# Moving the latent product, the normalised rows and the value copies within the first half of a decoder kernel

## The chip, the cores and the metric

The kernel runs on one core of a Trainium2 chip. The metric is the time of one execution in microseconds on the device. Five engines take part: TensorE (PE; its weight loads are listed as PEld), VectorE (DVE), ScalarE (ACT), GpSimd (POOL) and SyncE (SP), whose queue issues most transfers. Each engine works through its own instructions in a fixed order and waits on semaphores.

## The reference

The reference is one decoder layer for 16 sequences (batches) of 128 tokens of width 256: a causal self attention through a 64-wide latent and a 32-wide compressed space, a causal grouped attention over a context, and a mixture of 32 experts, of which each token takes up to 8.

```python
# x, ctx: (16, 128, 256)
x = x + latent_attention(layernorm(x))     # latent product, compress, layernorm, q, k, v, rotary,
                                           # causal softmax, back to 256
q = (layernorm(x) @ w_q.T).reshape(B, S, 8, 4, 8)          # 8 groups of 4 heads of 8
k, v = ctx @ w_k.T, ctx @ w_v.T                            # one key and value per group
x = x + (causal_softmax(q @ k / sqrt(8)) @ v) @ w_o.T + b_o
h = layernorm(x)
probs = softmax(h @ gate.T)                                # 32 experts
top8 of probs, renormalised; kept while the running sum is below 0.8
x = x + sum over kept experts of weight * down(silu(g) * u)   # g, u from gate_up
```

## The kernel before

The first half works on one batch of 128 tokens after another, as a software pipeline: while one batch is in its first attention, the one before it is in the scores of its second attention, and those two and three batches back are in the output product, the router and the scatter. In the second half, blocks of 128 rows sorted by expert are read back, multiplied and scattered, and then summed for each token. The change lies in the first half alone.

The work of a batch `b` is cut into named steps, one function for each engine that takes part. The order in which an engine takes the steps is written out by hand: the table `AT` (lines 54 to 70) gives each step of each engine a planned time, to which `PERIOD` is added for each batch; `when` also reads `SOON` (from batch 13) and `END` (batch 15); `ORDER` sorts by that time. The planned times decide the order and nothing else: no engine waits for a time.

The steps that matter here, for batch `b`:

- `r4` (PE product 128x32, DVE statistics, POOL root), `r5` (DVE `chat`), `r6` (PE transposes it, DVE scales it to `chT`), `r7` (PE: the product `chT` by `wqkv_sb`, 160 columns; DVE: two products with cos and sin; POOL: their sum `qk`; ACT: the copy `v_sb`), `r8` (PE transposes `qk`, ACT copies `qkT`), `r9` (PE scores and mask, DVE row maximum), `r10` (ACT exponential), `r11` and `r12` (PE transpose and value product, ACT copies `probT` and `oT_sb`), `r13` (PE product with `wback`, DVE `x1` and its statistics): the first attention.
- `r15`, `r16` (query product), `r17` and `r17b` (PE turns the two halves of the queries, ACT copies each to `Q2`), `kv` (PE keys and values from the context; ACT copies the keys' high part to `kN` and the values to `va` and `vaL`; DVE computes the keys' low part, `klo`), `kT` (PE turns the keys, ACT makes eight copies to `KA`), `mx0` to `mx5` (PE scores, DVE maxima into `NM`, lines 789 and 791), `c` (PE turns the maxima, ACT copies them), `sm`, `s0` to `s5` (scores again, ACT exponentials), `pv0`, `pv1`, `vt`, `oT`, `wo`: the second attention.
- `n3` (DVE: normalised rows into `rowb`, line 815 through the helper at 695), `xT`, `lg`, `g1` to `g13` (router steps on DVE: `g5` starts the running sum and adds the selection to the total, `g6` to `g8` are running sums, `g9` to `g13` end in the weights `ce`), `rk` and `po` (the row's place in its expert's list: `pt`, its eight largest and `idx`), `sc0` to `sc6` (POOL scatters the row to seven experts).

The scores of a use of the ring of five PSUM banks may be overwritten when the reader named in `READ` (line 100) has signalled. On SP, `n3` of batch 1 stores one block of pad rows to `rows` and waits for POOL's `pad` before it; the other steps of that queue are the loads `ldx` (x and its transpose, released by `x1` of two batches back), `ldc` (context) and the weights.

The old order of a period on PE is `r4`, `r13` of the batch before, `sm` to `s4`, `r15`, `s5`, `r6`, `xT`, `pv0`, `r16`, `lg`, `pv1`, `r7`, `r17`, `kv`, `vt`, `rk`, `r8`, `r17b`, `r9`, `mx0`, `mx1`, `oT`, `mx2`, `r11`, `mx3`, `kT`, `mx4`, `r12`, `mx5`, `wo`, `c`.

Of the kernel before, what the change touches and what calls it, by code (L numbers as in the profile page):

```python
# [30 lines left out]
SEEN = 13  # L31
# [20 lines left out]

PERIOD = 18.74
AT = {
# [3 lines left out]
           "vt": 43.5, "oT": 46.6, "wo": 50.8, "xT": 56.9, "lg": 58.0, "rk": 62.9, "la1": 74.5 + (SEEN - 1) * PERIOD,  # L58
           "la2": 80 + (SEEN - 1) * PERIOD, "la3": 87.8 + (SEEN - 1) * PERIOD},
# [6 lines left out]
           "po": 62.9, "g7": 64, "g8": 73.7, "g9": 74.2, "g10": 75.2, "g11": 75.4, "g12": 75.6, "g13": 75.8, "la1": 77.4 + (SEEN - 1) * PERIOD,  # L66
           "la2": 83 + (SEEN - 1) * PERIOD, "la3": 88.2 + (SEEN - 1) * PERIOD},
    "POOL": {"r1": -12, "r4": -2.2, "r7": 3.9, "r13": 17.4, "kL": 29.5, "r17": 46.3, "wo": 51.5, "xT": 60, "sc0": 74.6, "sc1": 77.4, "sc2": 80.5,
           "sc3": 82.6, "sc4": 84.5, "sc5": 86.4, "sc6": 87.7},
    "SP": {"ldx": -6.0, "ldc": -2.0, "n3": 42.5, **{f"w{n}": 25.0 + 12.0 * n for n in range(10)}}}  # L70
ONCE = {"mi", "mk", "wqs", "wqc", "la1", "la2", "la3"} | {f"w{n}" for n in range(10)}
PAIR0, PAIR = 47.1, 3.2
SOON = {"g7": (0, -1.2, 0), **{f"g{n}": (-6, -10.6, -12.5) for n in range(8, 14)}, **{f"sc{k}": (-5, -9.26 + 1.1 * k - (0, 2.8, 5.9, 8, 9.9, 11.8, 13.1)[k], -11 + 1.1 * k - (0, 2.8, 5.9, 8, 9.9, 11.8, 13.1)[k]) for k in range(SENT)}}
END = {
    "PE": {"oT": 46.9, "wo": 50.1, "xT": 53.3, "lg": 56.5, "rk": 59.7},
    "ACT": {"oT": 47.3, "xT": 53.6, "g1": 57},
    "DVE": {"wo": 50.6, "n3": 52.2, "g1": 56.9, "g2": 57.9, "g3": 58, "g4": 58.1, "g5": 58.2, "po": 60.3, "g6": 61, "g7": 61.1},
    "POOL": {"r17": 28.5, "wo": 48.4}}
PAIRS = {
    "PE": {"T0": 41.5, "T1": 41.6, "G0": 45.2, **{f"P{q}": PAIR0 + PAIR * q for q in range(EARLY)}, "cn": 59.8, "pk": 63},  # L80
# [7 lines left out]
def when(engine, step, at, b):  # L88
    if b == NB - 1 and step in END.get(engine, {}):
        at = END[engine][step]  # L90
    elif b >= SEEN and step in SOON:
        at += SOON[step][b - SEEN]
    return at + PERIOD * b
# [3 lines left out]
                                          + [(at + PERIOD * (NB - 1), s, 0) for s, at in PAIRS[e].items()])] for e, steps in AT.items()}  # L97
ENDING = [(s, NB - 1) for s in ("oT", "wo", "xT", "lg", "rk")]

READ = {"kv": ("klo", 1), "kT": ("KA", 1), **{f"mx{u}": ("rmax", u + 1) for u in range(6)}, "c": ("Q3c", 2),  # L100
        **{f"s{i}": ("e", i + 1) for i in range(6)}, "vt": ("on", 1),
        "oT": ("oT2_sb", 1), "wo": ("x2", 1), "xT": ("xT_sb", 1), "lg": ("eall", 1), "rk": ("pt", 1),
        "la1": ("grp", 2), "la2": ("cums", 1), "la3": ("lists", 2)}
USES = [(s, b) for s, b in ORDER["PE"] if s in READ and (s, b) not in ENDING]
TURN = {use: k for k, use in enumerate(USES)}


def decoder_kernel(nc, x, xT, ctxT, maskT, wgu, wd, gateT, wtokv, wcompT, woutresT, wc2l, wqkv, gb, bout, bo,
                   wq, wkv, wo, con1, con2, out):
    f32, f32r, bf16, i32 = mybir.dt.float32, mybir.dt.float32r, mybir.dt.bfloat16, mybir.dt.int32  # L110
    ALU, ACT, AX = mybir.AluOpType, mybir.ActivationFunctionType, mybir.AxisListType.X

    with ExitStack() as ctx:
# [3 lines left out]
        def two(name, shape, dt=f32):  # L117
            return [sb(f"{name}_{p}", shape, dt) for p in range(2)]
# [93 lines left out]
        pad = sb("pad", [P, PITCH])  # L212
# [35 lines left out]
        names = ("wsum w_tok w_first w_kv w_small w_more wgu wd setup_v setup_g setup_p folded zw "  # L248
                 "cen mv1 xeps c mvc rsc chat chatT chT qkv rc rsn qk v_sb qkT qkT_sb "
# [4 lines left out]
                 "tab snap grp cums pick lists "  # L254
# [1 line left out]
        S = {n: ctx.enter_context(nc.semaphore("s_" + n)) for n in names}  # L256
# [7 lines left out]
        def nth(name, b, k=1):  # L264
            return b * PER.get(name, 1) + k
# [223 lines left out]
        def _(act):  # L489
# [5 lines left out]
            def copy(o, i):  # L495
                return ac.activation(o, i, ACT.Copy)  # L496
# [53 lines left out]
            def kv(b):  # L550
                o = ring_bank("kv", b)
                act.wait_ge(S["kv"], nth("kv", b))
                copy(kN3[b % 2][:, :, 0:3:2, :], o[:, 0:GD].rearrange("p (f c) -> p f c", f=2).unsqueeze(2).to_broadcast([P, 2, 2, QR]))
                if b == 0:
                    act.wait_ge(S["setup_g"], 19)
                if b >= 2:
                    act.wait_ge(S["pv"], nth("pv", b - 2, 2))
                copy(va_g[b % 2][:, :, :, 0:HD], o[:, GD:2 * GD].rearrange("p (k n d) -> p n k d", n=2, k=4))
                if b == 0:
                    act.wait_ge(S["vl"], 6)  # L560
                for n in range(2):
                    last = copy(vaL_g[b % 2][n * H:n * H + H, n, :, 0:HD], o[0:H, GD:2 * GD].rearrange("p (k n d) -> p n k d", n=2, d=HD)[:, n, :, :])
                last.then_inc(S["va"], 1)
# [89 lines left out]
            def pair(q):  # L653
# [16 lines left out]
                if q - 1 in FETCH:  # L670
# [1 line left out]

            schedule("ACT", {"xt0": lambda _: xt(0), "xt1": lambda _: xt(1), "th0": lambda _: tanh(0), **{f"P{q}": lambda _, q=q: pair(q) for q in range(EARLY)},
                      "mk": mk, "r7": r7, "r8": r8, "r10": r10, "r11": r11, "r12": r12, "r15": r15, "r16": r16, "r17": q_rows(0), "r17b": q_rows(1),
                      "kv": kv, "kT": kT, "c": c, **{f"s{i}": s_(i) for i in range(6)}, "pv1": pv,
                      "oT": oT_, "xT": xT, "g1": g1})

            for q in range(EARLY, NPAIR):
# [7 lines left out]
        def _(dve):  # L686
# [204 lines left out]
            def po(b):  # L891
                dve.wait_ge(S["rnk"], nth("rnk", b))
                if b == NB - 1:
                    dve.wait_ge(S["tab"], 4)
                v.tensor_tensor(pt[:, :], ring_bank("rk", b)[:, 0:NE], M16[b % 2][:, :], ALU.mult).then_inc(S["pt"], 1)
                dve.wait_ge(S["pt"], nth("pt", b))
                v.max(rowb[b % 2][:, D + NE:D + NE + TOP], pt[:, :]).then_inc(S["p8"], 1)
                dve.wait_ge(S["p8"], nth("p8", b))
                v.tensor_scalar(idx[b % 2][:, :], rowb[b % 2][:, D + NE:D + NE + TOP], -1.0, None, ALU.add).then_inc(S["idx"], 1)
# [137 lines left out]
            def pl(_):  # L1037
# [3 lines left out]
            schedule("DVE", {"la1": la1, "la2": la2, "la3": la3, "mi": mi, "mk": mk, "r1": r1, "r4": r4, "r5": r5, "r6": r6, "r7": r7, "r9": r9, "r10": r10, "r13": r13, "wqc": wq_centred, "r16": r16,  # L1041
                      "kv": kv, **{f"mx{u}": mx(u) for u in range(6)}, "vt": on, "wo": wo_, "n3": n3,
                      "g1": g1, "g2": g2, "g3": g3, "g4": g4, "g5": g5, **{f"g{6 + n}": sums(n) for n in range(3)}, "g9": g9, "g10": g10, "g11": g11,
                      "g12": g12, "g13": g13, "po": po, "cn": cn, "pl": pl,
                             **{f"me{q}": lambda _, q=q: meta(q) for q in range(EARLY + 1)}, **{f"ab{q}": lambda _, q=q: ab(q) for q in range(EARLY + 1)}})

            def last_sums(b):
# [42 lines left out]
        def _(pe):  # L1090
# [16 lines left out]
            def ring(use, b):  # L1107
# [458 lines left out]
```

## Time and profile before

| what | value |
|---|---|
| runs | 519.25, 512.9, 513.54 us; median 513.54 |
| the profiled execution, its own time | 510.99 us |
| its span, first to last instruction | 509.2 us |
| granted TensorE clock, mean of the span | 0.977 |
| busy in the span: PE, DVE, ACT, POOL | 456.6, 377.4, 318.0, 327.8 us |

The span is the time from the first to the last instruction of the one execution that the profiler took; the time of an execution holds some 1.8 us more. Engines overlap, so busy times do not add up to the span. Matmul records overlap each other: the next one starts before the record of the last one ends.

### The profile page before, as it was taken

To read this page: it belongs to the slowest core of one execution; us is meant where nothing else is said; L and a number is where in the kernel's file an instruction comes from. 1 tells how busy PE (TensorE), PEld (TensorE's weight loads), DVE (VectorE), ACT (ScalarE), POOL (GpSimd) and SP (SyncE) were. 2 spreads that over 40 slices of the span, in tenths; PEclk is the share of its full clock that TensorE was granted. 3 is DMA by queue.
4 is the path that set the end of the run, shared out by engine and by line. 5 is a ranking of instruction groups with operands and counts; after the bars stand their busy time and mean duration, and the time that the engine had idled before them with its cause. 6 is when DMAs were issued, how large, how long until landed. Compare 5 with 4: busy or idle time off the path is not lost.

```text
span 509.2 us, 12310 instructions
## 1 busy us (share of the span) xinstructions
PE 456.6 (90%) x3120; PEld 390.7 (77%) x3120; DVE 377.4 (74%) x1854; ACT 318.0 (62%) x869; POOL 327.8 (64%) x473
## 2 busy tenths in 40 slices
PE   4779999999999999999988999999999999989920
PEld 2567777787777787877757999889999999888810
DVE  4356788888877888877986886655656568998986
ACT  2477778777778777777726565555656565555520
POOL 4112266777776787767667777777776767665770
PEclk9999999999999999999989999999999999999975
DMA  6431436862323232232128679999755679998875
GB/s 191 135 103 60 168 137 210 228 183 80 102 93 104 94 113 80 97 102 76 63 87 253 205 240 309 306 303 279 229 145 168 193 216 329 351 316 309 276 252 183
DMA packets 52261, 93.79 MB, mean 184 GB/s; under 512 B 9974, under 2 KB 41246, under 8 KB 52002
## 3 DMA queue, kind: packets, MB, share of 16 engines
q1 hardware_dynamic: 37346, 46.11, 31.0%
q0 software_dynamic: 12240, 32.14, 16.9%
q10 hardware_dynamic: 2608, 14.76, 8.7%
q8 instruction: 28, 0.46, 0.4%
q14 instruction: 39, 0.32, 0.2%
HBM read 53.61 MB, written 43.41 MB: 191 GB/s over the span
## 4 chain that ended last, share of the span: by engine, by line
PE 53%; DVE 20%; DMA 9%; issue 5%; SPq 5%; ACT 5%; POOL 2%; POOLq 0%; ACTq 0%; DVEq 0%
PE bank L1411 11%; PE bank L1443 7%; DVE NM L789 7%; PE bank L1104 6%; PE bank L1245 4%; PE bank L1362 4%; DVE NM L791 4%; PE bank L1287 4%; DMA qN<-rows 3%; PE bank L1261 3%; DMA pool_a<-rows 2%; SPq L366 2%; PE bank L1433 2%; SPq L361 2%; PE bank L1166 2%
## 5 line engine op out<-in xcount | busy, mean ns | idle before, releaser
L469 POOL DMA_INDIRECT rows<-rowb,idx x112 | 110.9, 990 | 54.9 <-DVE rowb L889 28.2
L1411 PE MATMUL bank<-wgu_sb,PT 128*128 x572 | 105.0, 326 | 0.9 <-ACT PT L496 0.9
L1411 PEld LDWEIGHTS bank<-wgu_sb,PT 128*128 128x128 f32 x572 | 91.3, 190 | 1.0 <-issue 1.0
L479 POOL DMA_INDIRECT parts<-PT,dst_all x72 | 72.0, 999 | 28.5 <-issue 21.2
L496 ACT ACTIVATE PT<-bank 128x512 f32<-128x512 f32 x108 | 61.6, 593 | 26.0 <-PE bank L1443 19.3
L1443 PE MATMUL bank<-wd_sb,VC 96*128 x286 | 73.6, 379 | 0.0
L589 ACT ACTIVATE PT<-bank 128x512 f32<-128x512 f32 x96 | 53.7, 621 | 4.7 <-PE bank L1261 4.6
L1443 PEld LDWEIGHTS bank<-wd_sb,VC 96*128 96x128 f32 x286 | 52.2, 190 | 4.1
L623 ACT ACTIVATE PT<-bank 128x192 f32<-128x192 f32 x72 | 23.7, 329 | 45.5 <-PE bank L1411 45.5
L998 DVE SCALAR_TENSOR_TENSOR PT<-PT,bank 128x192 f32<-128x192 f32 x72 | 25.1, 349 | 35.8 <-ACT PT L623 35.8
L496 ACT ACTIVATE Q<-bank 9x256 fp32r<-9x256 f32 (+1 forms) x96 | 42.5, 442 | 11.5 <-PE bank L1240 9.8
L789 DVE TENSOR_REDUCE NM<-bank 128x4 f32<-128x512 f32 x64 | 41.2, 684 | 1.6 <-PE bank L1227 0.7
L496 ACT ACTIVATE VC<-bank 96x256 f32<-96x256 f32 (+1 forms) x88 | 36.7, 417 | 9.0 <-PE bank L1292 7.6
L1004 DVE SCALAR_TENSOR_TENSOR PT<-PT,wsl,bank 128x96 f32<-128x96 f32 x143 | 38.6, 312 | 2.6
L572 ACT ACTIVATE KA<-bank,con 105x128 fp32r<-105x128 f32 x128 | 34.7, 382 | 0.2 <-PE bank L1210 0.2
L1362 PE MATMUL bank<-con,pool_a 128*128 128x128 f32 x192 | 29.2, 275 | 1.9 <-DMA pool_a<-rows 1.9
L1226 PE MATMUL bank<-KA,Q 97*128 97x512 f32 x64 | 28.2, 451 | 2.7 <-DVE NM L789 1.6
L419 POOL TENSOR_TENSOR scalars<-scalars 128x1 f32<-128x1 f32 x48 | 27.2, 568 | 3.9 <-POOL scalars L417 0.2
L479 POOL DMA_INDIRECT parts<-yb,dst_all x23 | 23.6, 1028 | 9.3 <-issue 6.1
L479 POOL DMA_INDIRECT parts<-ctx_all,dst_all x24 | 24.0, 1000 | 8.3 <-issue 6.5
L1362 PEld LDWEIGHTS bank<-con,pool_a 128*128 128x128 f32 x192 | 23.2, 141 | 7.8 <-DMA pool_a<-rows 4.1
L479 POOL DMA_INDIRECT parts<-wq_sb,dst_all x24 | 24.0, 1000 | 8.1 <-issue 7.2
(270 smaller groups left out, 1145.5 us busy)
## 6 DMA issues: line engine op xcount, KB each, us to landing
pool_a<-rows SPq DMA_DIRECT2D x96, 148.5 KB
qN<-rows SPq DMA_DIRECT2D x47, 148.5 KB
wgu_sb<-wgu_d SPq DMA_DIRECT2D x8, 768.0 KB, 4.8
rows<-pad SPq DMA_DIRECT2D x33, 152.0 KB
pool_a<-parts ACTq DMA_DIRECT2D x5, 896.0 KB, 7.2
KA<-parts ACTq DMA_DIRECT2D x5, 896.0 KB
Q<-parts ACTq DMA_DIRECT2D x5, 896.0 KB
wd_sb<-wd_d SPq DMA_DIRECT2D x2, 1536.0 KB, 11.3
```

The costliest lines, as they stand in the source:

```text
L469: gp.indirect_dma_start(out=rows, out_offset=bass.IndirectOffsetOnAxis(ap=idx[b % 2][:, k:k + 1], axis=0), in_=rowb[b % 2][:, :], in_offse ...
L479: gp.indirect_dma_start(out=parts, out_offset=bass.IndirectOffsetOnAxis(ap=dst[q % NDST][:, j:j + 1], axis=0), in_=yb[q % FEED][:, j, :], ...
L496: return ac.activation(o, i, ACT.Copy)
L572: last = ac.activation(KA[b % 2][0:MR, g, :], o[0:MR, hf * P:(hf + 1) * P], ACT.Copy, scale=own8[0:MR, g:g + 1])
L589: ac.activation(PT[:, i, :, :].rearrange("p h n -> p (h n)"), ring_bank(f"s{i}", b)[:, :], ACT.Exp, scale=float(HD) ** -0.5).then_inc(S["e ...
L789: last = v.tensor_reduce(NM[:, 2 + pair, at:at + HG], scores.rearrange("p (g m) -> p g m", g=HG), AX, ALU.max, negate=True)
L1004: last = v.scalar_tensor_tensor(hv[q % 2][:, j, :], av[q % 2][:, j, :], wsl[q % 2][:, j:j + 1], halves[:, j, NI:2 * NI], ALU.mult, ALU.mult)
L1104: last = t.matmul(o, xT[:, k * P:(k + 1) * P], w[:, k, :], start=k == 0, stop=k == KC - 1)
L1226: t.matmul(o[:, :], queries(b, 1, pair), keys.rearrange("p g m -> p (g m)"), start=True, stop=False)
L1362: last = t.transpose(XT_PS[q % 2][:, j * D + k * P:j * D + (k + 1) * P], xblk[q % FEED][:, j, k * P:(k + 1) * P], ident)
L1411: last = t.matmul(GU_PS[q % 2][:, j * 2 * NI:(j + 1) * 2 * NI], xTb[q % 2][:, j, k * P:(k + 1) * P], wgu_sb[:, k, one_of(expert[i]), :].sq ...
L1443: last = t.matmul(Y_PS[q % 2][:, j * D:(j + 1) * D], hTb[q % 2][:, j, :], wd_sb[:, one_of(expert[2 * q + j]), :].squeeze(1), start=True, s ...
```

## The change

The tables `AT`, `SOON` and `END` get other planned times, and with them these steps of a batch another place:

- PE: `r7` goes from behind `pv1` to directly behind `r16`; `r8` to ahead of `r17`; `r9` to directly behind `kv`; `r11` ahead of `oT`; `r12` ahead of `mx3`; `r13` from behind the next `r4` to ahead of `c`.
- ACT: `r7` ahead of `pv1`; `r8` ahead of `r17`; `r10` ahead of `r17b`; `r12` ahead of `kT`. The step `kv` is cut in two: `kv` keeps the key copy and signals `kh`; the value copies become `kva`, which waits for `klo` and stands behind `r17b`.
- DVE: `n3`, `g5` and `g6` go to ahead of `r5`; `po` is cut in two, and its second part `px` (the eight largest and `idx`) goes with `g7` to directly behind `r5`; `g5`, `g6`, `px` and `g7` thereby come one period later for their batch; `r7` ahead of `g1` and `r16`; `r9` ahead of `vt`. `kv` waits for `kh` instead of `va`.
- POOL: `r7` from behind `sc1` and `xT` to behind `sc0`.
- SP: the pad store `n3` of batch 1 goes from ahead of `ldx` of batch 4 to behind it and ahead of `ldc` of batch 4.
- The ring bank of `kv` is free when `va` is signalled, and no longer with `klo`.

The order of the last two batches' own steps changes little, and that of the second half not at all.

```diff
-    "PE": {... "r7": 3.5, "r8": 6.8, "r9": 7.9, "r11": 9.9, "r12": 11.9, "r13": 15.3,
+    "PE": {... "r7": 1.7, "r8": 3, "r9": 5.9, "r11": 9, "r12": 10, "r13": 13.4,
-    "ACT": {... "r7": 5.7, "r8": 7.3, "r10": 8.2, "r12": 12,
+    "ACT": {... "r7": 3.95, "kva": 7.9, "r8": 4.6, "r10": 7, "r12": 10.3,
-    "DVE": {... "r5": -1.5, "r7": 4.8, "mk": 6, "r9": 8.6, "n3": 55.7, "g5": 61.8, "g6": 62.1, "g7": 64,
+    "DVE": {... "r5": -2.45, "r7": 2.3, "mk": 5, "r9": 5.95, "n3": 53.6, "g5": 72.4, "g6": 72.45, "px": 72.6, "g7": 73,
-    "POOL": {... "r7": 3.9,
+    "POOL": {... "r7": 2.3,
-    "SP": {... "n3": 42.5,
+    "SP": {... "n3": 54,
-READ = {"kv": ("klo", 1), ...
+READ = {"kv": ("va", 1), ...
             def kv(b):                      # ScalarE
                 o = ring_bank("kv", b)
                 act.wait_ge(S["kv"], nth("kv", b))
-                copy(kN3[b % 2][:, :, 0:3:2, :], ...)
+                copy(kN3[b % 2][:, :, 0:3:2, :], ...).then_inc(S["kh"], 1)
+
+            def kva(b):
+                o = ring_bank("kv", b)
+                act.wait_ge(S["klo"], nth("klo", b))
             def kv(b):                      # VectorE
-                dve.wait_ge(S["va"], nth("va", b))
+                dve.wait_ge(S["kh"], nth("kh", b))
                 v.tensor_tensor(pt[:, :], ring_bank("rk", b)[:, 0:NE], M16[b % 2][:, :], ALU.mult).then_inc(S["pt"], 1)
+
+            def px(b):
                 dve.wait_ge(S["pt"], nth("pt", b))
```

## Rows read from the trace of the kernel before

**Rows 1.** Windows, five batch periods: length, then busy us (count) of PE, PEld, DVE, ACT, POOL, clock, DMA.

```profile
75.41:151.92 76.51, 74.00 (x566) 60.29 (x565) 63.00 (x265) 59.47 (x181) 56.26 (x91) 1.00 0.50 150
```

**Rows 2.** Chain of waits, first half, pairs of score maxima: start, us, what.

```profile
44.31 1.29 DVE NM L789 x2
...
60.30 1.20 DVE NM L789 x2
...
75.41 1.29 DVE NM L789 x2
...
151.92 1.29 DVE NM L789 x2
...
167.85 1.20 DVE NM L789 x2
```

**Rows 3.** Timeline of PE in one period: start, us, line, out<-in [idle before].

```profile
125.13 0.30 PE L1240 MATMUL bank<-con,NM 128*128 128x128 f32 x1 [0.23 <-DVE NM L791]
...
130.34 1.13 PE L1104 MATMUL bank<-wq_sb,pool_a 128*128 128x256 f32 x4
131.31 0.53 PE L1104 MATMUL bank<-gate_sb,pool_a 128*128 128x32 f32 x4
...
132.77 0.54 PE L1140 MATMUL bank<-wqkv_sb,chT 128*128 128x160 f32 x2
...
135.41 0.49 PE L1151 MATMUL bank<-qkT 128*128 128x128 f32 x2 [0.25 <-ACT qkT L496]
135.66 0.31 PE L1152 MATMUL bank<-causalr,nident 128*128 128x128 f32 x1
135.99 0.47 PE L1226 MATMUL bank<-KA,Q 97*128 97x512 f32 x1
```

**Rows 4.** Chain of waits of the same period: `r13` and the mask of `r9`.

```profile
125.86 0.51 PE bank L1166 x2
...
135.90 0.06 PE bank L1152
```

**Rows 5.** Timeline of DVE, same period: `chat`, `n3`, `ce`, `chT`, first of `px`.

```profile
128.30 0.31 DVE L695 TENSOR_SCALAR chat<-bank,mv_lnc,scalars 128x32 f32<-128x32 f32 x1 [0.68 <-POOL scalars L419]
...
128.88 0.41 DVE L695 TENSOR_SCALAR rowb<-x,mv_ln,scalars 128x256 f32<-128x256 f32 x1
...
129.93 0.24 DVE L889 TENSOR_SCALAR rowb<-ce,scalars 128x32 f32<-128x32 f32 x1
130.08 0.39 DVE L737 TENSOR_SCALAR chT<-bank,gb_sb 32x128 f32<-32x128 f32 x1
...
135.60 0.20 DVE L897 MAX8 rowb<-pt 128x8 f32<-128x32 f32 x1
```

**Rows 6.** Timeline of ACT, same period: value copies, `qkT`, second query copy.

```profile
134.57 0.40 ACT L496 ACTIVATE vaL<-bank 64x32 f32<-64x32 f32 x2
134.99 0.37 ACT L496 ACTIVATE qkT<-bank 32x256 f32<-32x256 f32 x1
135.27 0.57 ACT L496 ACTIVATE Q<-bank 96x512 fp32r<-96x512 f32 x1
```

**Rows 7.** Timeline of POOL, same period: the power of `r13`, `sc0`, `r7`.

```profile
128.50 0.60 POOL L419 TENSOR_TENSOR scalars<-scalars 128x1 f32<-128x1 f32 x1
131.05 1.04 POOL L469 DMA_INDIRECT rows<-rowb,idx  x1 [1.95 <-DVE rowb L889]
...
133.85 0.31 POOL L433 TENSOR_TENSOR qk<-rope_c,rope_s 128x64 f32<-128x64 f32 x1 [0.30 <-DVE rope_s L742]
```

**Rows 8.** Timeline of the start: ACT's key copies and PE's `r13` of batch 0.

```profile
16.35 2.17 ACT L572 ACTIVATE KA<-bank,con 105x128 fp32r<-105x128 f32 x8
...
18.79 1.19 PE L1166 MATMUL bank<-wback,oT_sb 128*128 128x256 f32 x2 [1.00 <-ACT oT_sb L496]
```

**Rows 9.** Timeline of DVE in the two long periods.

```profile
54.41 0.43 DVE L690 BATCH_NORM_STATS2 st_ln<-pool_a 128x6 f32<-128x256 f32 x1 [1.45 <-DMA pool_a<-x_d]
...
166.88 0.77 DVE L864 TENSOR_TENSOR cum<-cum 128x8 f32<-128x8 f32 x1
```

**Rows 10.** All instructions of line 695: ns min/median/max, first and last start.

```profile
L695 DVE TENSOR_SCALAR rowb<-x,mv_ln,scalars x16: 402/408/414, 51.0 to 282.7; 128x256 f32<-128x256 f32 x16
```

More of the change, by code:

```diff
@@ L59 @@
            "la2": 80 + (SEEN - 1) * PERIOD, "la3": 87.8 + (SEEN - 1) * PERIOD},
[1 row of a table removed]
[1 row of a table added]
            "r17": 24.6, "r17b": 26.4, "c": 33.8, "s0": 34.9, "s1": 36.4, "s2": 37, "s3": 37.6, "s4": 38.1, "s5": 39.4, "pv1": 41.8,
            "oT": 46.9, "xT": 57.8, "g1": 60.1},
[1 row of a table removed]
[1 row of a table added]
            "wqc": 17, "r16": 22.2, "mx0": 27.9, "mx1": 28.6, "mx2": 29.3, "mx3": 30.2, "mx4": 31, "mx5": 31.5,
[1 row of a table removed]
-           "po": 62.9, "g7": 64, "g8": 73.7, "g9": 74.2, "g10": 75.2, "g11": 75.4, "g12": 75.6, "g13": 75.8, "la1": 77.4 + (SEEN - 1) * PERIOD,
[1 row of a table added]
+           "po": 62.9, "px": 72.6, "g7": 73, "g8": 73.7, "g9": 74.2, "g10": 75.2, "g11": 75.4, "g12": 75.6, "g13": 75.8, "la1": 77.4 + (SEEN - 1) * PERIOD,
            "la2": 83 + (SEEN - 1) * PERIOD, "la3": 88.2 + (SEEN - 1) * PERIOD},
-    "POOL": {"r1": -12, "r4": -2.2, "r7": 3.9, "r13": 17.4, "kL": 29.5, "r17": 46.3, "wo": 51.5, "xT": 60, "sc0": 74.6, "sc1": 77.4, "sc2": 80.5,
+    "POOL": {"r1": -12, "r4": -2.2, "r7": 2.3, "r13": 17.4, "kL": 29.5, "r17": 46.3, "wo": 51.5, "xT": 60, "sc0": 74.6, "sc1": 77.4, "sc2": 80.5,
            "sc3": 82.6, "sc4": 84.5, "sc5": 86.4, "sc6": 87.7},
-    "SP": {"ldx": -6.0, "ldc": -2.0, "n3": 42.5, **{f"w{n}": 25.0 + 12.0 * n for n in range(10)}}}
+    "SP": {"ldx": -6.0, "ldc": -2.0, "n3": 54, **{f"w{n}": 25.0 + 12.0 * n for n in range(10)}}}
 ONCE = {"mi", "mk", "wqs", "wqc", "la1", "la2", "la3"} | {f"w{n}" for n in range(10)}
 PAIR0, PAIR = 47.1, 3.2
-SOON = {"g7": (0, -1.2, 0), **{f"g{n}": (-6, -10.6, -12.5) for n in range(8, 14)}, **{f"sc{k}": (-5, -9.26 + 1.1 * k - (0, 2.8, 5.9, 8, 9.9, 11.8, 13.1)[k], -11 + 1.1 * k - (0, 2.8, 5.9, 8, 9.9, 11.8, 13.1)[k]) for k in range(SENT)}}
+SOON = {"n3": (0, 2.1, 0), "g5": (-10.6, -10.6, 0), "g6": (-10.35, -10.35, 0), "px": (-9.65, -9.65, 0), "g7": (-9, -10.2, 0), **{f"g{n}": (-6, -10.6, -12.5) for n in range(8, 14)}, **{f"sc{k}": (-5, -9.26 + 1.1 * k - (0, 2.8, 5.9, 8, 9.9, 11.8, 13.1)[k], -11 + 1.1 * k - (0, 2.8, 5.9, 8, 9.9, 11.8, 13.1)[k]) for k in range(SENT)}}
 END = {
@@ L76 @@
     "ACT": {"oT": 47.3, "xT": 53.6, "g1": 57},
-    "DVE": {"wo": 50.6, "n3": 52.2, "g1": 56.9, "g2": 57.9, "g3": 58, "g4": 58.1, "g5": 58.2, "po": 60.3, "g6": 61, "g7": 61.1},
+    "DVE": {"wo": 50.6, "n3": 52.2, "g1": 56.9, "g2": 57.9, "g3": 58, "g4": 58.1, "g5": 58.2, "po": 60.3, "px": 60.35, "g6": 61, "g7": 61.1},
     "POOL": {"r17": 28.5, "wo": 48.4}}
@@ L98 @@
 ENDING = [(s, NB - 1) for s in ("oT", "wo", "xT", "lg", "rk")]
-READ = {"kv": ("klo", 1), "kT": ("KA", 1), **{f"mx{u}": ("rmax", u + 1) for u in range(6)}, "c": ("Q3c", 2),
+READ = {"kv": ("va", 1), "kT": ("KA", 1), **{f"mx{u}": ("rmax", u + 1) for u in range(6)}, "c": ("Q3c", 2),
         **{f"s{i}": ("e", i + 1) for i in range(6)}, "vt": ("on", 1),
@@ L552, in kv @@
                 act.wait_ge(S["kv"], nth("kv", b))
-                copy(kN3[b % 2][:, :, 0:3:2, :], o[:, 0:GD].rearrange("p (f c) -> p f c", f=2).unsqueeze(2).to_broadcast([P, 2, 2, QR]))
+                copy(kN3[b % 2][:, :, 0:3:2, :], o[:, 0:GD].rearrange("p (f c) -> p f c", f=2).unsqueeze(2).to_broadcast([P, 2, 2, QR])).then_inc(S["kh"], 1)
+            def kva(b):
+                o = ring_bank("kv", b)
+                act.wait_ge(S["klo"], nth("klo", b))
                 if b == 0:
@@ L674, in _ @@
                       "mk": mk, "r7": r7, "r8": r8, "r10": r10, "r11": r11, "r12": r12, "r15": r15, "r16": r16, "r17": q_rows(0), "r17b": q_rows(1),
-                      "kv": kv, "kT": kT, "c": c, **{f"s{i}": s_(i) for i in range(6)}, "pv1": pv,
+                      "kv": kv, "kva": kva, "kT": kT, "c": c, **{f"s{i}": s_(i) for i in range(6)}, "pv1": pv,
                       "oT": oT_, "xT": xT, "g1": g1})
@@ L1043, in _ @@
                       "g1": g1, "g2": g2, "g3": g3, "g4": g4, "g5": g5, **{f"g{6 + n}": sums(n) for n in range(3)}, "g9": g9, "g10": g10, "g11": g11,
-                      "g12": g12, "g13": g13, "po": po, "cn": cn, "pl": pl,
+                      "g12": g12, "g13": g13, "po": po, "px": px, "cn": cn, "pl": pl,
                              **{f"me{q}": lambda _, q=q: meta(q) for q in range(EARLY + 1)}, **{f"ab{q}": lambda _, q=q: ab(q) for q in range(EARLY + 1)}})
```

10 rows, old and new, of tables (AT, names) are left out of this document.

## The prediction

> **What bounds the kernel now.** The change touches only the first half (attention and routing, 16 batches in a software pipeline), so I read that half by stages. First the busy times of a stretch of exactly five batch periods [rows 1]: TensorE is busy 74.00 of 76.51 us at a granted clock of 1.00, VectorE 63.00, ScalarE 59.47, GpSimd 56.26. TensorE bounds the stage, and its recorded idle time is 2.51 us in five periods, 0.50 us in each. No reordering can win more than that in a steady period, unless the modelled ends of matmuls hide a wait.
>
> Second the chain of waits, where the first two score reductions of a batch recur [rows 2]. From 75.41 to 151.92 us lie five periods, 15.30 us each. Two periods stand out: 44.31 to 60.30 (15.99) and 151.92 to 167.85 (15.93). Third the timelines of one period, by engine [rows 3 to 7]; all clock times below are of this period. The two recorded holes of TensorE are there: 0.23 us ahead of `c` (125.13), which waits for the last score maximum, and 0.25 us ahead of `r9` (135.41), which waits for the copy `qkT` on ScalarE. That copy (134.99) stands behind the query copy and the value copies; the last of those begin at 134.57. Then `mx0` (135.99) waits for the second query copy (135.27, 0.57 us).
>
> **The change part by part.** TensorE first, from the reductions to the next `mx0`.
>
> *`r13` ahead of `c`.* It held 0.51 us of the chain behind `c` [rows 4]. Now it runs while VectorE reduces maxima. The hole there is 0.23 us and the signal to `c` some 0.15 more, so `c` is late by 0 to 0.28; I take 0.07, as most of 0.51 fits. Everything from `c` to the query product `r16` then comes 0.44 earlier. The exponentials on ScalarE gain less, but pv's waits have that much slack.
>
> *`r7` behind `r16`.* Before, `r16` ended its place at 131.31, `lg` and the rest of the value product followed, and `r7` came at 132.77 [rows 3]: 1.46 us of work now stands behind `r7`, which covers the rope, the GpSimd sum and the copies that `r8` and `r9` wait for. TensorE comes to `r7` at 131.31 - 0.44 = 130.87. Is `chT` there? On VectorE `chat` began at 128.30 after 0.68 us idle for GpSimd's root, and `chT` at 130.08, 1.78 later [rows 5]. The row normalisation `n3` (0.41, next instruction 0.3 to 0.4 later) moves out of these 1.78 into the idle 0.68, with the three small instructions of `g5` and `g6`, some 0.35 together; so they just fit, and `chat` stays at about 128.3. Into the 1.78 come `px` (two instructions, the first 0.20, with the signal between some 0.32) and `g7` (some 0.2). `chT` therefore begins at 128.32 + 1.78 - 0.35 + 0.55 = about 130.4 to 130.45, ends 0.39 later and reaches TensorE at about 130.97: a new wait of 0.1 us. If `px`, `g7` and their signals cost 0.1 less there is none; every 0.1 more costs 0.1.
>
> *`r8` ahead of the first query half.* It needs `qk` from GpSimd. Before, the first scatter of a batch began 0.88 after `ce` ended (129.93 + 0.24 to 131.05) and took 1.04 [rows 5, 7]. `ce` stands ahead of `chT` and is late with it, by some 0.36, so the scatter ends at about 132.46; `r7` on GpSimd, now second behind it, adds 0.31: 132.8. TensorE is ready at 130.97 + 0.3 (`r7`) + 1.46 = 132.75. A wait of some 0.1 with the signal. Of the seven scatters only the other six now stand behind `r7`; since the engine had a 0.30 hole ahead of `r7` before, that costs them nothing.
>
> *`r9` ahead of `r17b`.* Its two matmuls take 0.25 (135.41 to 135.66) and 0.06 [rows 3, 4], 0.31 that lay beside the second query copy and now come before the matmuls it copies. The hole ahead of `r9` goes; but the copy, 0.57, and the 0.15 from its end (135.84) to `mx0` (135.99) [rows 3, 6] stay bare. The same hole returns one step later.
>
> *ScalarE.* The value copies (`kva`) leave the place ahead of `qkT`. They now wait for `klo` from VectorE, behind `r17b`, and behind them stand the copies of `r11`, `oT`, `r12` and the eight key copies of `kT`; ring banks of `kv` come free later, and the step that needs one is `oT`. I cost it at nothing: from `mx0` to the next `c` lie 4.4 us (135.99 to 125.13 + 15.30), and ScalarE's copies in them are the value copies (some 0.5), the key copies (2.17, [rows 8]) and three of 0.3 to 0.4, some 3.7. Without that cover it would cost their length.
>
> Sum of a period: -0.51 + 0.07 + 0.1 + 0.1 + 0.31 = +0.07. The second query copy no longer queues behind `qkT`, which may give back some hundredths; I take +0.05. With neither new wait and `c` on time it is -0.2 to -0.3; with both twice as long +0.3. From the fourth batch to the fourteenth there are eleven such periods: +0.55 (-3.3 to +3.3).
>
> *Single places.* (a) Start: `oT_sb` stands behind the eight key copies of batch 0, 2.17 us, and `r13` waits for it [rows 8]. Now it goes first; but VectorE takes `r4` of batch 1 ahead of `r13`, and TensorE computes that `r4` behind `r13`, and the query weights' sums follow. Between 0 and -1.2; I take -0.45. (b) The store of the pad rows on SyncE's queue waited for GpSimd's `pad` with the x load of batch 4 behind it; VectorE waited 1.45 us for that load in the long period [rows 9]. The store now stands behind that load, ahead of a context load that has slack. Its 15.99 should become 15.30: -0.69. (c) In the other long period a running sum of `g7`, eight elements, took 0.77 us between `kv` and the score reductions [rows 9], while GpSimd issued a scatter. `g7` leaves that place: -0.63, and 0 if another instruction is caught instead. Together -1.77.
>
> The last two batches and the whole second half keep their order; they only start earlier or later.
>
> At one place the Trainium skill speaks against the change. Row first: GpSimd's power took 0.60 us from 128.50 [rows 7], and `n3` began inside it, at 128.88, and took 0.41; all 16 `n3` took 0.40 to 0.41 [rows 10]. So neither held the other by more than some hundredths. By the Trainium skill ("SBUF — State Buffer", section "Who interferes with whom") a VectorE instruction in a two-port mode (a tensor-scalar one such as `n3` can run in it) and a GpSimd instruction lock each other out for a whole instruction, whoever comes first. By it `n3` in its new place would meet the power that `chat` waits for; that is the second rival.
>
> **The rivals.** *Faster: the holes close and nothing opens.* `chT` and `qk` come in time, `c` isn't delayed, and 0.25 to 0.5 of the idle time of a period goes [rows 1]: with 0.35 it is 11 x 0.35 = 3.9, and 513.54 - 1.77 - 3.9 = 507.9 us. For it: my two waits are 0.1 each, within the error of the walk. Against it: the bare query copy ahead of `mx0`.
>
> *Slower: `n3` and GpSimd's power hold each other.* Place: VectorE between `r13` and `chat`. If `n3` is held until the power ends, or the power until `n3` ends, `chat` comes 0.38 late, and as TensorE already waits for `chT` all of it counts: 11 x 0.38 = 4.2, so 513.54 - 1.77 + 0.55 + 4.2 = 516.5. It decides from the point where `chT` begins after 130.3. The same price comes if `px` meets such a hold. Against it stand the rows just named.
>
> *The change does not do what it says:* the early load and the moved `g7` bring nothing, because the next wait is as long, or the hold catches the key cast. Then 513.54 + 0.55 = 514.1.
>
> **How the numbers follow.** The sum of -1.77 + 0.55 = -1.2 is made against the profiled execution, 510.99 us (span 509.2 and 1.8 around it), which would become 509.8. The median shown is 513.54, 0.5% above that execution, and one of its runs is 519.25; the forecast is for the median: 513.54 - 1.2 = 512.3 us. Chances: the forecast (510 to 514) 0.47, the faster rival 0.22, the slower one 0.18, no effect 0.10, and 0.03 for something else. The range reaches from 506.5 (past the faster rival's middle, near the end where all idle time goes) to 517.5 (the slower rival and a twice as long wait for `qk`). A measurement of this kernel can tell about 2%, 10 us, from no change. The idle time of all steady periods, 5.5 us, and the single places, 1.8 to 2.5, do not reach it: faster 0.04, same 0.92, slower 0.04.
>
> **What the profile after would show.** Right: no hole ahead of `r9` and `c`, a hole of some 0.7 to 0.8 between `r17b` and `mx0`, holes of about 0.1 ahead of `r7` and `r8`, periods of 15.2 to 15.4, the long periods gone, and the first reduction earlier by about half a microsecond. Wrong: `chat` later than 3.2 us behind `c`, or `n3` longer than 0.41 (slower rival); periods under 15.1 (faster rival); a long period that remains. What would upset all of it: a score reduction that starts late because the key cast or another small VectorE instruction is held in each period, which costs up to 0.6 a time.

## The result, and the profile after

The changed kernel took 519.36 us (median of 12 runs) beside 513.34 us for the kernel before (12 runs): a ratio of 1.0101, 95% interval 1.0066 to 1.0136. It is slower by about 1%, where 512.3 us was forecast with a range of 506.5 to 517.5. Timed again later, it gave 518.76 us and 1.0075 (1.0028 to 1.0121). Medians here and below count every run; the ratios leave out the runs that fell in a slower state of the chip. The execution profiled after the change took 518.85 us, span 517.0.

First the same stage, five steady periods of the changed kernel by windows; the columns are those of [rows 1], and `...` in a block marks rows left out.

```profile
75.21:153.11 77.90, 73.51 (x566) 59.33 (x565) 63.97 (x266) 61.31 (x180) 55.98 (x91) 1.00 0.49 147
```

A period has grown from 15.30 to 15.58 us at the same clock, while TensorE's busy time fell by 0.1 a period. So TensorE's recorded idle time is 0.38 more. Where the first score maximum of a batch begins on VectorE gives the rest (timeline: start, length, instruction, idle time before it and its releaser).

```profile
44.65 0.69 DVE L793 TENSOR_REDUCE NM<-bank 128x4 f32<-128x512 f32 x1 [0.66 <-PE bank L1233]
59.75 0.69 DVE L793 TENSOR_REDUCE NM<-bank 128x4 f32<-128x512 f32 x1 [0.69 <-PE bank L1233]
75.21 1.29 DVE L793 TENSOR_REDUCE NM<-bank 128x4 f32<-128x512 f32 x2 [0.64 <-PE bank L1233]
...
200.02 1.29 DVE L793 TENSOR_REDUCE NM<-bank 128x4 f32<-128x512 f32 x2 [0.62 <-PE bank L1233]
...
216.32 1.29 DVE L793 TENSOR_REDUCE NM<-bank 128x4 f32<-128x512 f32 x2 [0.62 <-PE bank L1233]
...
248.76 0.69 DVE L793 TENSOR_REDUCE NM<-bank 128x4 f32<-128x512 f32 x1 [0.69 <-PE bank L1233]
267.54 0.68 DVE L793 TENSOR_REDUCE NM<-bank 128x4 f32<-128x512 f32 x1
```

Against [rows 2] the long second period is gone (15.10, it was 15.91 by the starts on VectorE). But each steady one is 0.28 longer, one is 16.30 (the wait shown next is 0.78 there), and the last one is 18.78 where it was 16.55. From the first batch's maximum to the last batch's this half takes 237.42 us, before 232.18: +5.24, nearly all of the result (+4.25 in the profile taken when it was timed again).

The view of waits, which adds up the idle time of each engine by what ended it, has one line that the kernel before has nowhere (us in total, times, longest):

```profile
DVE rowb L699 <- DMA rows<-rowb,idx: 6.6, 12, 1.6
```

Twelve times VectorE waits for a scatter to land before `n3` (line 699 writes `rowb`). One period of VectorE, against [rows 5]:

```profile
97.38 0.41 DVE L699 TENSOR_SCALAR rowb<-x,mv_ln,scalars 128x256 f32<-128x256 f32 x1 [0.33 <-DMA rows<-rowb,idx]
...
98.05 0.31 DVE L699 TENSOR_SCALAR chat<-bank,mv_lnc,scalars 128x32 f32<-128x32 f32 x1
...
99.99 0.24 DVE L893 TENSOR_SCALAR rowb<-ce,scalars 128x32 f32<-128x32 f32 x1
100.14 0.39 DVE L741 TENSOR_SCALAR chT<-bank,gb_sb 32x128 f32<-32x128 f32 x1
...
112.96 0.42 DVE L699 TENSOR_SCALAR rowb<-x,mv_ln,scalars 128x256 f32<-128x256 f32 x1 [0.30 <-DMA rows<-rowb,idx]
```

the first and the last scatter of that period on GpSimd,

```profile
101.11 1.04 POOL L469 DMA_INDIRECT rows<-rowb,idx  x1 [2.91 <-DVE rowb L893]
...
110.39 0.96 POOL L469 DMA_INDIRECT rows<-rowb,idx  x1 [0.30 <-issue]
```

and the chain of waits where it passes from the last scatter of the period before to `n3`:

```profile
94.79 2.49 DMA rows<-rowb,idx
...
97.38 0.41 DVE rowb L699
```

Together with the rows ahead of it this is a closed loop. `n3` of batch b writes the buffer `rowb` of batch b-2, and the code lets it do so only when that batch's seven scatters have landed. Behind `n3` on VectorE's queue stands `ce` of batch b-1, which releases batch b-1's scatters, whose landing `n3` of batch b+1 waits for, one period on. Round the loop: `n3` to `ce` 2.61, `ce` to the first scatter 1.12, first to last scatter 9.28, last scatter's start to the next `n3` 2.57 (2.49 of it the landing). The sum is 15.58 us, the period. Stretches from one `n3` to the next add up to the period in any kernel; here none of them has slack. VectorE lists no idle time from `n3` to `ce`, GpSimd waits 2.91 us for `ce` and then stands idle only 0.16 to 0.30 ahead of each scatter, for its own issue, and `n3` starts as the landing is through. In the kernel before the loop was there with slack: `n3` to `ce` 1.05 and `ce` to the first scatter 1.12 [rows 5, 7], to the last scatter 9.88,

```profile
140.93 0.97 POOL L469 DMA_INDIRECT rows<-rowb,idx  x1 [0.30 <-issue]
```

and, if the landing takes as long there, again 2.57: 14.62 in a period of 15.30, so some 0.7 to spare.

TensorE of the same period, against [rows 3]: the holes ahead of `c` and `r9` are gone, the bare query copy ahead of `mx0` is there as forecast.

```profile
94.62 0.27 PE L1246 MATMUL bank<-con,NM 128*128 128x128 f32 x1
...
100.58 0.54 PE L1146 MATMUL bank<-wqkv_sb,chT 128*128 128x160 f32 x2
...
102.56 0.39 PE L1152 MATMUL bank<-con,qk 128*32 128x128 f32 x2
...
103.60 0.39 PE L1157 MATMUL bank<-qkT 128*128 128x128 f32 x2
...
105.73 0.47 PE L1232 MATMUL bank<-KA,Q 97*128 97x512 f32 x1 [0.77 <-ACT Q L496]
```

In the last two periods the same wait is 1.59 and 1.42 us. Behind the second one stands the copy `stack` that a step of the routing lists, `la1`, needs on TensorE. VectorE, then TensorE:

```profile
256.14 0.41 DVE L699 TENSOR_SCALAR rowb<-x,mv_ln,scalars 128x256 f32<-128x256 f32 x1 [1.42 <-DMA rows<-rowb,idx]
...
256.92 0.19 DVE L859 COPY stack<-Msum 128x96 bf16<-128x96 bf16 x1
```

```profile
257.26 0.16 PE L1343 MATMUL bank<-ones,stack 128*128 128x1 bf16 x1 [1.60 <-DVE stack L859]
```

### The profile page after: what moved, and what is told of

Same layout as the page of the kernel before. It is cut to its first block, busy times and chain, and to the rows that moved or that the text cites. A ratio compares the mean times of both kernels' runs of the same rounds, so it can differ in the third digit from the quotient of the medians.

```text
span 517.0 us, 12325 instructions
## 1 busy us (share of the span) xinstructions
PE 454.6 (88%) x3120; PEld 388.5 (75%) x3120; DVE 378.9 (73%) x1854; ACT 323.6 (63%) x869; POOL 326.4 (63%) x473
## 4 chain that ended last, share of the span: by engine, by line
PE 33%; POOL 19%; DMA 15%; DVE 14%; issue 12%; SPq 3%; ACT 2%; POOLq 0%; DVEq 0%; ACTq 0%
POOL rows L469 13%; PE bank L1417 11%; PE bank L1449 7%; DMA rows<-rowb,idx 6%; PE bank L1368 4%; DMA pool_a<-rows 3%; PE bank L1439 2%; POOL parts L479 2%; PE bank L1110 2%; POOL x L448 2%; DMA qN<-rows 2%; DMA KA<-parts 2%; POOL KL L442 1%; SPq L361 1%; DVE NM L793 1%
## 5 line engine op out<-in xcount | busy, mean ns | idle before, releaser
L1417 PE MATMUL bank<-wgu_sb,PT 128*128 x572 | 106.4, 329 | 0.5 <-ACT PT L496 0.5
L1417 PEld LDWEIGHTS bank<-wgu_sb,PT 128*128 128x128 f32 x572 | 92.4, 192 | 0.6 <-issue 0.6
L1449 PE MATMUL bank<-wd_sb,VC 96*128 x286 | 74.9, 385 | 0.0
L1439 PE MATMUL bank<-con,PT 128*96 128x128 f32 x143 | 27.7, 274 | 2.1 <-DVE PT L1010 2.1
```

The lines of the kernel that those rows point to most:

```text
L1417: last = t.matmul(GU_PS[q % 2][:, j * 2 * NI:(j + 1) * 2 * NI], xTb[q % 2][:, j, k * P:(k + 1) * P], wgu_sb[:, k, one_of(expert[i]), :].sq ...
L1439: last = t.transpose(HT_PS[q][0:NI, j * P:(j + 1) * P], hv[q % 2][:, j, :], ident)
L1449: last = t.matmul(Y_PS[q % 2][:, j * D:(j + 1) * D], hTb[q % 2][:, j, :], wd_sb[:, one_of(expert[2 * q + j]), :].squeeze(1), start=True, s ...
```

## The experiments

All kernels were run in three groups of four, each group beside runs of the kernel before on its chip. "Period" is the usual one from the fifth batch on; "last" is when the last batch's first score maximum begins in the trace, 261.83 in the kernel before.

| kernel | period, us | last, us | median, us | ratio to before (95%) |
|---|---|---|---|---|
| e1_four_rows | 15.20 | 260.39 | 509.45 | 0.9934 (0.9899 to 0.9968) |
| e2_n3_back | 15.69 | 267.84 | 517.93 | 1.0105 (1.0064 to 1.0146) |
| e3_latent_only | 15.66 to 16.03 | 268.50 | 520.41 | 1.0151 (1.0099 to 1.0203) |
| e4_router_only | 15.67 | 268.89 | 518.21 | 1.0137 (1.0086 to 1.0189) |
| e5_before_four | 15.30 | 261.68 | 513.11 | 0.9931 (0.9897 to 0.9966) |
| e6_wait_alone | 15.60 | 267.31 | 517.56 | 1.0039 (1.0004 to 1.0074) |
| e7_router_four | 15.21 | 260.88 | 512.43 | 0.9953 (0.9922 to 0.9984) |
| e8_q_first | 15.09 | 258.86 | 508.78 | 0.9875 (0.9826 to 0.9924) |
| after_again | 15.60 | 266.25 | 518.76 | 1.0075 (1.0028 to 1.0121) |
| e1_again | 15.18 | 260.97 | 510.33 | 0.9934 (0.9898 to 0.9971) |
| e5_again | 15.32 | 264.44 | 511.67 | 0.9965 (0.9936 to 0.9995) |
| e9_qk_before_scatter | 14.92 | 259.18 | 507.59 | 0.9838 (0.9775 to 0.9900) |

**e1_four_rows**: the changed kernel with four buffers: `n3` now waits for the batch four back, so the same chain has three periods instead of one. The code is cut to the lines that matter; GpSimd's and SyncE's waits change likewise.

```diff
-rowb = two("rowb", [P, PITCH])           # idx and S["sc"] likewise
+rowb = [sb(f"rowb_{p}", [P, PITCH]) for p in range(4)]
-if b >= 2: dve.wait_ge(S["sc"][b % 2], landed(b - 2, SENT))
+def sent(b): return 16 * SENT * (b // 4 + 1)
+if b >= 4: dve.wait_ge(S["sc"][b % 4], sent(b - 4))
```

> The changed kernel with four row and index buffers in place of two, and a landing semaphore for each: the row normalisation n3 and the transposed copy now wait for the scatters of the batch four back, not two back. Nothing else differs.
> Theory A (n3, ahead of chat in VectorE's order, waits for the landing of the earlier batch's last scatter, and chat, chT, r7 and the rest are late with it): the waits on a row landing vanish from VectorE, n3 starts 0.3 us earlier, chat stands 3.2 us behind c instead of 3.43, steady periods are 15.3 to 15.4 instead of 15.59, the period of 16.30 is a usual one, the hole ahead of la1 in the last first-half batch (1.60) is gone. Eleven periods of 0.24, 0.7 for the long one and 1.4 to 1.6 for the tail: 4 to 5 us less than the changed kernel, a ratio to the kernel before of about 1.00.
> Rival B (n3 and GpSimd's power hold each other, the slower rival of the prediction): n3 still runs into the power; period 15.59 and ratio 1.01 as in the changed kernel.
> Rival C (the new order on TensorE and ScalarE costs it, n3's wait is covered): n3's wait goes, the period stays at 15.5 or above, ratio 1.008 to 1.01.

Measured: no wait for a landing; 15.20; ratio 0.9934, and in the later group 510.33 us beside 518.76 for the changed kernel, 1.6% less. One period of VectorE:

```profile
111.03 0.41 DVE L703 TENSOR_SCALAR rowb<-x,mv_ln,scalars 128x256 f32<-128x256 f32 x1
...
111.70 0.31 DVE L703 TENSOR_SCALAR chat<-bank,mv_lnc,scalars 128x32 f32<-128x32 f32 x1
...
113.79 0.39 DVE L745 TENSOR_SCALAR chT<-bank,gb_sb 32x128 f32<-32x128 f32 x1
```

With `c` at 108.66, `chat` follows 3.04 later (3.43 in the changed kernel) and `chT` 5.13 (5.52): all 0.39 is `n3`'s wait. The last two periods together take 32.83, before 32.96. Theory A holds with more than its size; rivals B and C fall. This half is only 1.2 us shorter than in the kernel before (231.02 from first to last maximum, 232.18). That is 0.2% of the time, where the ratio shows 0.7%; the rest is taken up at e5. Four periods are longer (15.5 to 15.7). In one of them GpSimd's first scatter starts 0.31 later behind `ce`; in the other three VectorE stands idle for 0.20 to 0.42 ahead of `n3`, with no releaser in the trace. Why, it doesn't show.

**e6_wait_alone**: e1 with the one needless wait put back.

```diff
-if b >= 4: dve.wait_ge(S["sc"][b % 4], sent(b - 4))
+if b >= 2: dve.wait_ge(S["sc"][(b - 2) % 4], sent(b - 2))
```

> The first experiment (four buffers) with one wait put back that its data does not need: n3 again waits for the landing of the scatters two batches back. GpSimd's token column keeps the later wait.
> Theory A: this wait alone is the harm: steady periods back at 15.55 to 15.6, chat 3.4 behind c, the hole of 1.4 to 1.6 ahead of la1 back, ratio to the kernel before 1.008 to 1.012, some 1.6% above the first experiment.
> Rival E (the first experiment's gain came from GpSimd's wait or from the memory being elsewhere): periods stay at 15.2, ratio 0.993 to 0.997.

```profile
97.05 0.41 DVE L703 TENSOR_SCALAR rowb<-x,mv_ln,scalars 128x256 f32<-128x256 f32 x1 [0.46 <-DMA rows<-rowb,idx]
```

Measured: period 15.60, the hole ahead of `la1` back (1.72), and from the first batch's maximum to the last one's 6.6 us more than in e1 (237.66 to 231.02). The wait alone makes the whole difference of this half. The ratio, 1.0039, is lower than expected; see e5.

**e2_n3_back**: the changed kernel with `"n3": 53.6` on VectorE set back to 55.7.

> The changed kernel with n3 alone put back behind chat, where it stood before.
> Theory A: n3 comes 0.7 us later and waits for no landing; chat stands 3.2 us or less behind c, but n3's 0.41 and its signal lie between chat and chT again, so r7 is late by about 0.2: periods of 15.4 to 15.5 instead of 15.59, the hole ahead of la1 in the tail gone. 3 to 4.5 us less than the changed kernel, ratio to the kernel before 1.001 to 1.004.
> Rival B: n3 is out of the power's way, so the same as theory A.
> Rival C: 15.55 or above in the steady periods.

Measured: 15.69, worse than the changed kernel in its periods. `chT` came early (100.74, 4.95 behind `c`), so the expectation missed the place. VectorE's `n3` and TensorE's transposition of it:

```profile
99.55 0.41 DVE L699 TENSOR_SCALAR rowb<-x,mv_ln,scalars 128x256 f32<-128x256 f32 x1
```

```profile
100.11 0.41 PE L1105 MATMUL bank<-con,rowb 128*128 128x128 f32 x2 [0.40 <-DVE rowb L699]
```

With `r13` ahead of `c`, TensorE comes earlier to the transposition `xT`, and now waits 0.40 for `n3` itself. So this order of TensorE needs `n3` early. The period is also what rival C named (15.55 or above), but through this wait.

**e3_latent_only**: all router steps on VectorE set back (`n3`, `g5`, `g6`, `px`, `g7`, `r5`).

> The changed kernel with all router steps on VectorE where they stood before (n3 behind chat; g5, g6 ahead of the root; the top-8 and g7 behind the scaling): what is left of the change is the order of TensorE, ScalarE, GpSimd and the loads, and the split copy of the value and key halves.
> Theory A (the harm is in the VectorE part): chT is there 5.31 us behind c or earlier, r7 waits for nothing, steady periods of 15.1 to 15.35; the long period from the held running sum (0.6) can come back; no landing waits. 509 to 513 us, a ratio to the kernel before of 0.992 to 1.00.
> Rival C (the order of TensorE and ScalarE costs it): periods of 15.5 and above, ratio 1.005 or above.

Measured: 1.0151, where a gain was expected. TensorE's step `oT` and what is late on VectorE:

```profile
108.43 0.44 PE L1105 MATMUL bank<-con,pool_a 128*128 128x128 f32 x2 [0.83 <-ACT vaL L496]
```

```profile
106.54 0.51 DVE L905 TENSOR_SCALAR idx<-rowb 128x8 int32<-128x8 f32 x1
106.96 0.76 DVE L778 CAST kN<-padcol 128x2 fp32r<-128x2 f32 x1
107.63 0.21 DVE L779 TENSOR_TENSOR kN<-bank,kN 128x64 fp32r<-128x64 f32 x1
```

The value copies now wait for the key halves (line 779), these stand behind the top-8, `idx` and a cast of two elements a row, and `oT` waits for the bank. `idx` took 0.51 instead of 0.17 and the cast 0.76 instead of 0.16. Such a cast, with 0.83 ahead of `oT`, is in three periods only; in the usual ones of 15.66 `idx` alone is long (0.50) and `oT` waits 0.22, which is not all of what they lost. The numbers are rival C's: without the router steps' moves this part of the change costs time. So the later value copies are free only because the router steps left that place.

**e4_router_only**: the kernel before with these VectorE moves alone.

> The kernel before with only the router steps on VectorE moved (n3, g5, g6 ahead of the root and chat, the top-8 and g7 ahead of chT); TensorE, ScalarE, GpSimd and the loads keep their order.
> Theory A: n3 waits 0.2 to 0.4 us for the landing of the earlier scatters, chat is 0.2 to 0.3 late, but r7 stands 1.46 us further behind on TensorE, so most of that is covered: periods of 15.3 to 15.45; in the tail the hole ahead of la1 (1.4 to 1.6) comes; the period with the held running sum loses its 0.6. Ratio to the kernel before 1.00 to 1.006.
> Rival C: this part is harmless: ratio 1.00 or below, and no hole ahead of la1.

```profile
98.14 0.41 DVE L695 TENSOR_SCALAR rowb<-x,mv_ln,scalars 128x256 f32<-128x256 f32 x1 [0.70 <-DMA rows<-rowb,idx]
...
113.79 0.41 DVE L695 TENSOR_SCALAR rowb<-x,mv_ln,scalars 128x256 f32<-128x256 f32 x1 [0.67 <-DMA rows<-rowb,idx]
```

Measured: 15.65 to 15.69, ratio 1.0137. I had expected TensorE's distance to cover most of the wait; it doesn't, as the wait returns in each period. Its stretches here are 2.61 + 1.12 + 9.34 + 2.58 = 15.65.

**e7_router_four**: e4 with the four buffers of e1.

> The kernel before with the router steps on VectorE moved and with four buffers, so that n3 waits for no landing; TensorE, ScalarE, GpSimd and the loads as before.
> Theory A: the moves alone came out 1.4% above the kernel before with the landing wait; without it chat, ce and qk are 0.3 to 0.4 earlier: no hole ahead of the product of qk, period 15.3 as before or a little under (the hole ahead of c of 0.23 and that ahead of r9 remain), ratio 0.997 to 1.002.
> Rival F (moving top-8, idx and g7 ahead of chT costs by itself, as they delay the scaling ce and the first scatter): periods 15.45 to 15.6, ratio 1.005 to 1.01.

Measured: 15.21, ratio 0.9953 and no wait for a landing, 0.44 a period less than e4; rival F falls. Two things stand out: even without any latent move the period is 0.09 under the kernel before, and the second period is 15.23 although the load of x is as late as before:

```profile
55.26 0.43 DVE L694 BATCH_NORM_STATS2 st_ln<-pool_a 128x6 f32<-128x256 f32 x1 [1.61 <-DMA pool_a<-x_d]
```

**e5_before_four**: the kernel before with four buffers, a control.

> The kernel before with the four row and index buffers and four landing semaphores of the first experiment; its order is untouched. A control for that experiment.
> Theory A (the buffers help only because n3 moved ahead of the landing): in the kernel before n3 starts after the landing anyway, so nothing changes: periods 15.28 to 15.32, ratio 0.998 to 1.002.
> Rival D (the four buffers help by themselves, through the token column on GpSimd or the scatters): ratio 0.993 to 0.997, as in the first experiment, and shorter periods.

Measured: every period within 0.02 us of the kernel before's and the last maximum at 261.68, so the buffers do nothing to the order of this half. Yet the ratio came out 0.7% lower. Its repeat, with the changed kernel and e1 beside it:

> The kernel before with four row buffers, once more. Its first half was the same as that of the kernel before to 0.15 us, its ratio 0.993.
> Without an effect of the buffers on the second half: ratio 0.998 to 1.002, and the 0.993 was chance.
> Rival D: 0.991 to 0.996 again.

> The first experiment (four row buffers) once more. The first half of its trace was only 1.4 us shorter than that of the kernel before, its median 3 us.
> Theory A alone: 1.4 us of 513, ratio 0.996 to 0.999.
> Rival D (the four buffers also shorten the second half by 2 to 3 us, whatever the order of the first half): ratio 0.991 to 0.995, as before.

> The changed kernel once more, beside the first experiment and its control on the same chip, so that the three can be compared directly.
> Theory A: ratio to the kernel before 1.007 to 1.014 again, steady periods 15.58 to 15.6.

Measured: 0.9965, 0.9934 and 1.0075; e1's repeat lies in rival D's range, the control's just outside it. (The repeat of e5 lost 2.0 us in its first two periods, 16.21 and 16.38, none later.) A few tenths of a per cent thus seem to come with the buffers, outside this half's order. The rest of the span behind the last batch's maximum is 250.1 us in the profile of e5 and 244.3 in that of its repeat, 247.4 in the kernel before, so where they come from stays open. It is no part of the loop: e1 and e6 have the same buffers.

**e8_q_first**: e1 with `r9` behind `r17b` on TensorE and its followers likewise.

```diff
-PE "r9": 5.9    ACT "r10": 7      DVE "r9": 5.95
+PE "r9": 7.9    ACT "r10": 7.8    DVE "r9": 8.6
```

> The first experiment (four buffers) with r9 (the latent score product) behind the second half of the query product on TensorE again, its reduction on VectorE behind the key halves, and the exponential r10 behind the second query copy on ScalarE. A try at a faster kernel.
> Theory: the second query copy lies bare ahead of mx0 (a hole of 0.77 in each period); its matmuls now end 0.3 earlier and r9 runs beside the copy: the hole falls to 0.45 to 0.5, periods 14.9, 13 times 0.3 gives 3.5 to 4 us: ratio to the kernel before 0.985 to 0.989.
> Rival: r9's reduction on VectorE then comes when the first score reduction wants to start, or the probabilities come too late for the next step on TensorE (0.3 each): periods 15.2 and above, ratio 0.993 or above.

```profile
103.25 0.47 PE L1236 MATMUL bank<-KA,Q 97*128 97x512 f32 x1 [0.44 <-ACT Q L500]
```

Measured: the hole ahead of `mx0` fell by 0.33 as expected, the period by only 0.1: the next late thing takes the rest. The ratio, 0.9875, is in the range, but only in part for the reason given: this half is 1.6 us shorter than in e1 (229.42, 231.02), where 3.5 to 4 had been forecast.

**e9_qk_before_scatter**: e8 with `qk` ahead of the first scatter on GpSimd (`"sc0": 74.6` to 77.31) and the last scatter behind the roots (`"sc6": 87.7` to 92.56).

> The eighth experiment (four buffers, query halves ahead of the latent score product) with two steps moved on GpSimd: the sum qk of a batch now goes ahead of the first scatter of the batch before (it stood behind it), and the last scatter of a batch goes behind the three roots of the next periods. A try at a faster kernel.
> Theory: in the eighth experiment the hole ahead of mx0 fell by 0.33 but the period by only 0.1, as the next thing late is qk, which waits 1.04 us for the first scatter; in four periods that scatter starts 0.3 later and the period is 15.45. With qk ahead, steady periods fall to 14.85 to 14.95 and the four long ones to the same: 4 us less than the eighth, ratio 0.979 to 0.985.
> Rival: the scatters, 0.7 later, push the roots on GpSimd and with them chat: periods 15.1 to 15.5, ratio 0.987 to 0.995.

Measured: 14.92, as expected if the late thing was `qk` behind a scatter; the two moves were not tried apart. Some periods of 15.3 remain. 507.59 us and 0.9838 are the lowest of all, with an interval that overlaps e8's.

## Why the prediction was wrong

The step that failed is the move of `n3`: "moves out of these 1.78 into the idle 0.68 [...] so they just fit, and `chat` stays at about 128.3". The sizes were right, as e1 shows: with nothing to wait for, `chat` comes 3.04 behind `c` (forecast 3.17). (The sum for `chT`, 128.32 + 1.78 - 0.35 + 0.55, is 130.30 and not 130.4 to 130.45. That is 5.17 behind `c`, where e1 has 5.13, and by the prediction's own numbers it leaves no new wait ahead of `r7`: -0.03 a period and not +0.07.) What I left out is that `n3` has a wait of its own, in the code next to it, which never showed in the trace of before because it was met some 0.7 us earlier. I moved the instruction by 1.4 (from 3.75 behind `c` to 2.37 in e1), and never asked what it waits for. Put into the sum, the loop's 15.58 gives +0.28 in each of eleven periods, not +0.05. Over these periods the trace shows +3.51 in all (172.16 from 59.75 to 231.91, before 168.65), the gain from the held `g7` in it, where the prediction has +0.55 and -0.63 for `g7`, together -0.08.

"The last two batches [...] keep their order" failed for the same reason: `n3` waited 1.59 and 1.42 there, and with `la1` behind the second one the last two periods grew by 2.67 (1.52 in the second profile) where I had nothing. In e1 that is gone.

The slower rival named the right engine, place and about the right price (0.38 in `chat`; e1 to the changed kernel 0.39), but another mechanism; that the price fits is chance. `n3` and GpSimd's power overlap and neither is longer: in e1 `n3` ran 0.41 from 126.23, the power 0.57 from 126.11. Elsewhere VectorE instructions are held beside GpSimd's, in the kernel before:

```profile
57.20 0.74 DVE L846 TENSOR_SCALAR cum<-e,scalars 128x8 f32<-128x8 f32 x1
57.85 0.64 DVE L850 TENSOR_TENSOR Msum<-Msum,M 128x32 bf16<-128x32 bf16 x1
```

These take 0.23 and 0.17 otherwise, and here each ends with a wide GpSimd instruction (0.73 from 57.18, 0.61 from 57.85). By the Trainium skill ("SBUF — State Buffer", section "Who interferes with whom") a tensor-scalar instruction of VectorE can run in the two-port mode that locks GpSimd out or is locked out by it, and one with two inputs in SBUF contends with a GpSimd instruction that reads SBUF. The trace agrees in these two rows, a tensor-scalar and a tensor-tensor one, and shows no such hold for `n3`.

The second period: -0.69 forecast by the x load, -0.81 measured. The time was about right, its reason not the only one: e7 keeps the late load and has 15.23, and e3, with the early load and the old router places, has 15.12. Either move is enough. The two held instructions just shown lie ahead of the maximum in that period; that the late load left them without cover is argued and was not tested by itself. The held `g7` is gone as forecast, 15.60 instead of 15.85 in a kernel whose usual period is 15.58. The gain at the start isn't settled: the first maximum came at 29.65 before, at 30.12 and 29.82 in two profiles after.

TensorE's steps stood up: no hole ahead of `c` and `r9`, 0.77 ahead of `mx0` (0.7 to 0.8 forecast), `r13` in its place. Two readings were too trusting. "No reordering can win more" than the recorded 0.50 took busy time at its word: e1 has a hole of 0.77 in each period and is still 0.1 shorter than the kernel before, as its busy time for the same work is 14.33 us a period instead of 14.80 (14.70 in the changed kernel):

```profile
74.48:120.02 45.54, 43.00 (x340) 35.72 (x339) 38.06 (x160) 36.79 (x108) 33.84 (x54) 1.00 0.64 186
```

And the value copies' cover, which I placed on ScalarE, needs VectorE's early key halves (e3). My expectations for e2 to e4 missed likewise: they walked one part while holding the others still.

## What to carry to other kernels

Before an instruction is moved earlier, read every wait in its code, the silent ones above all, and measure each one's slack in the trace. Where a buffer is reused through another engine and a DMA, add up the loop from the write to the landing and round to the next write: if the sum passes the period, the loop sets the period, whatever lies beside it. The stretches are not fixed: from the rows of before, with `n3` 1.56 further ahead of `ce`, the sum would be 14.62 + 1.56 = 16.18, but the string of scatters shrank by 0.60 when GpSimd's wait for `rope_s` left it. The cure here was another buffer, not another place: with four, the same order is 1.6% faster than with two, 5.6 to 6.4 us of it in this half.

## What was not expected of the hardware

A scatter's record on GpSimd lasts 0.96 to 1.04 us, but it landed 2.49 us after its start; the engine's row doesn't show when its source is free again. By the Trainium skill ("DMA: Bandwidth & Descriptors", section "Anatomy of one DMA — SWDGE (gpsimd) path") such a transfer costs about 2.0 us and its bytes at 436 kB per us, most of the 2.0 until the write is confirmed. An estimate by it for these 128 rows of 304 words (155,648 bytes) is 2.36 us; the trace's 2.49 is close to it.
